# Raw tokens transposed and projected with centred weights, the reciprocal deviation applied along the columns afterwards

### What is the reference?

```python
def _layernorm(x, axis=-1, eps=1e-05):
    m = jnp.mean(x, axis=axis, keepdims=True)
    v = jnp.var(x, axis=axis, keepdims=True)
    return (x - m) / jnp.sqrt(v + eps)
...
x = L0_attn_x
# attention: q = n @ Wq.T; k, v = split(n @ Wkv.T); softmax(causal(q k^T / sqrt(8))) v; @ Wo.T
x = x + _L0_attn_ref(_layernorm(x, axis=-1), L0_attn_Wq, L0_attn_Wkv, L0_attn_Wo)
# feed-forward: fp4_linear(silu(fp4_linear(x, w_gate)) * fp4_linear(x, w_up), w_down)
x = x + _L0_ffn_ref(_layernorm(x, axis=-1), L0_ffn_w_gate, L0_ffn_w_up, L0_ffn_w_down)
return x
```

### What does the change do?

The tokens are transposed and projected raw. A matrix `centring` (identity less 1/128) is multiplied into the three projection weights once, which takes the mean out. The reciprocal deviation is turned into a row of factors over all partitions by a product of its broadcast column with the identity (step "rows"), and DVE multiplies it in (step "scale"): behind the projection for q and chunks 0 and 1 (`LATE`), between transpose and projection for chunks 2 and 3. Normalising on DVE and ACT, and the shift on GpSimd, are gone. Chunk 0 heads the loads on the SP queue, and the own tokens follow the weights on the ACT queue. Only three rows of ones are set, for one pair by DVE and for the other seven by a DMA; the products read 99 rows instead of 128, and only those three rows of `QP` are cleared. All orders are made anew with other ranks, and scores may hold two PSUM banks, not three.

```diff
-ONES_BY_VEC = 3
+DEPTH = MAX_ROW + 3
-NORM_ON_ACT = (2, 3)
-ACT_LOADS = (1,)
+LATE = ('q', 0, 1)
+ACT_LOADS = ("q",)
-BANK_SHARE = {"score": 3, "prob": 5}
+BANK_SHARE = {"score": 2, "prob": 5}
-PATIENCE = {"pe": 0.1, "act": 0.49, "vec": 0.05, "pool": 0.01, "sp": 0.89, "dma": 0.0}
-RANK = {"score": -2.84, "max": -13.01, "ffn": 6.56, "weights": 31.96, "own": 4.35, "setup": (-15.24, -15.75, -14.29, -7.74, -7.50),
-        "proj_v": 36.73, "pv_lag": -0.66}
+PATIENCE = {"pe": 0.2, "act": 0.24, "vec": 0.05, "pool": 0.24, "sp": 1.03, "dma": 0.0}
+RANK = {"score": -3.91, "max": -27.05, "ffn": 3.17, "weights": 1.72, "own": 1.28, "setup": (-20.99, -14.77, -13.15, -12.38, -12.18),
+        "proj_v": 10.14, "pv_lag": -0.56}
...
# SP
+                elif kind == "ones":
+                    sp.wait_ge(ones_set, 1)
+                    sp.dma_start(KP[MAX_ROW:DEPTH, 1:PAIRS],
+                                 KP[MAX_ROW:DEPTH, 0:1].broadcast_to([DEPTH - MAX_ROW, PAIRS - 1, N])).then_inc(ones_spread, 16)
# GpSimd
+            nc.gpsimd.tensor_scalar(centring[:], ident[:], 1.0 / D, None, ALU.subtract).then_inc(centring_done, 1)
+            nc.gpsimd.memset(QP[MAX_ROW:DEPTH].rearrange("p a h i -> p (a h i)").bitcast(U32), 0).then_inc(qp_cleared, 1)
-                    nc.gpsimd.memset(QP[:].rearrange("p a h i -> p (a h i)").bitcast(U32), 0).then_inc(qp_cleared, 1)
# ACT
-                    nc.scalar.copy(KP[MAX_ROW:P, ONES_BY_VEC:PAIRS].bitcast(F32),
-                                   KP[MAX_ROW:P, 0:1].bitcast(F32).broadcast_to([P - MAX_ROW, PAIRS - ONES_BY_VEC, N // 2])
-                                   ).then_inc(ones_copied, 1)
-                        nc.scalar.activation(xn[:, n, t], x_sb[:, b, t], ACT.Identity, bias=shift[:, n, t:t + 1],
-                                             scale=rstd[:, n, t:t + 1]).then_inc(xn_done["act"], 1)
+                    if b in LATE:
+                        nc.scalar.copy(qk_rest[:, slot], ps[:, bank]).then_inc(shared_drained["act"], 1)
+                        continue
# DVE
+            nc.vector.memset(KP[MAX_ROW:DEPTH, 0].bitcast(U32), 0x3F803F80).then_inc(ones_set, 1)
-                        nc.vector.tensor_scalar(xn[:, n, t], tokens[:, t], mean_var[:, n, t, 0:1], rstd[:, n, t:t + 1],
-                                                ALU.subtract, ALU.mult).then_inc(xn_done["vec"], 1)
+                        data = qk_rest[:, n] if b in LATE else xn_T[:, n]
+                        nc.vector.tensor_tensor(data, data, factor, ALU.mult).then_inc(shared_drained["vec"], 1)
# PE
-                            mm = pe.transpose(bank[:, t * P:(t + 1) * P], xn[:, block_no(a[0]), t], ident[:])
+                            mm = pe.transpose(bank[:, t * P:(t + 1) * P], tokens, ident[:])
+                    elif kind == "rows":
+                        n = block_no(a[0])
+                        pe.wait_ge(rstd_done, n + 1)
+                        for t in range(block_tiles(a[0])):
+                            mm = pe.matmul(bank[:, t * P:(t + 1) * P], rstd[:, n, t:t + 1].broadcast_to([P, P]), ident[:],
+                                           start=True, stop=True)
+                    elif kind == "w_c":
+                        mm = pe.matmul(bank[:, 0:3 * D], centring[:], wa[:, 1:1 + 3 * D], start=True, stop=True)
-                                           KP[:, 2 * g + k, k0:k0 + w], start=(col == 0), stop=True, skip_group_check=True)
+                                           KP[0:DEPTH, 2 * g + k, k0:k0 + w], start=(col == 0), stop=True, skip_group_check=True)
```

More of the change, by code:

```diff
@@ L192, in whole_in_bank @@
 def whole_in_bank(b):
-    return b in SPLIT_ON_VEC[1:]
+    return b in SPLIT_ON_VEC and b not in LATE
 def stages(step):
@@ L220, in stages @@
         return (("sp", DMA_US) if spread_queue(*a) == "sync" else ("pool", POOL_DMA_US)), ("dma", SPREAD_US)
[L221 to L222 removed]
+    if kind == "proj_v":
+        return ("pe", 0.87), ("act", 1.3 if a[0] in LATE else 0.5)
+    if kind == "rows":
+        return ("pe", 0.11 * block_tiles(a[0])),
+    if kind == "scale":
+        return ("vec", 0.65 if a[0] != "q" else 0.7),
     if kind == "ln_stats":
@@ L249, in drained_by @@
         return ("rest_1", step[1]), "vec"
-    if step[0] in ("score", "out_T", "out_proj", "gate_up", "down") or step == ("proj", "q"):
+    if step[0] == "rows":
+        return ("scale", step[1]), "vec"
+    if step[0] in ("score", "out_T", "out_proj", "gate_up", "down"):
         return step, "vec"
@@ L263, in needs @@
         return after("load_w", by="act")
-    if kind == "ones":
-        return [need for c in ACT_LOADS for need in after("load", c, by="act")]
+    if kind == "load" and eng == "sp" and a[0] > 0:
+        return after("load", a[0] - 1, by="sp")
+    if kind == "ones" and eng == "sp":
+        return after("load", CHUNKS - 1, by="sp")
     if kind == "load_wf" and eng == "sp":
@@ L268, in needs @@
     if kind == "ln_stats":
-        return after("load", a[0], extra=LOAD_LATENCY) + (after("ln_norm", SETUPS[block_no(a[0]) - 2])
-                                                         if block_no(a[0]) >= 2 else [])
+        return after("load", a[0], extra=LOAD_LATENCY)
+    if kind == "x_T":
+        return after("load", a[0], extra=LOAD_LATENCY) if eng == "pe" else []
+    if kind == "scale":
+        return after("rows", a[0]) + after("proj" if a[0] in LATE else "x_T", a[0])
+    if kind == "w_c":
+        return after("load_w", extra=LOAD_LATENCY) if eng == "pe" else []
     if kind == "proj_v" and eng == "act":
-        return after("part_2", a[0])
-    if kind == "proj" and a[0] == "q" and eng == "pe":
-        return after("x_T", "q") + after("load_w", extra=LOAD_LATENCY)
+        return after("ln_rstd", a[0]) if a[0] in LATE else []
+    if kind in ("proj", "proj_v") and eng == "pe":
+        return after("x_T" if a[0] in LATE else "scale", a[0]) + after("w_c")
     if kind == "counts" and a[0] == 0:
@@ L281, in needs @@
         part = (Q_PARTS if b == "q" else K_PARTS)[r]
-        first = ("part_1" if b == "q" else "proj", b)
+        first = ("part_1" if b in LATE else "proj", b)
         part_there = [(first, "act", 0.0)] if part == 0 else after(("part_2", "part_3")[part - 1], b)
-        return part_there + (after("qp_zero") if b == "q" else [])
+        return part_there
     if kind == "score" and eng == "pe":
         blocks = ["q", bank_chunk(score_banks(UNITS[a[0]][0])[a[1]])]
-        return after("ones") + [need for b in blocks for r, _ in spreads(b) for need in after("spread", b, r, extra=DMA_LATENCY)]
+        return after("ones", extra=DMA_LATENCY) + [need for b in blocks for r, _ in spreads(b) for need in after("spread", b, r, extra=DMA_LATENCY)]
     if kind == "max" and eng == "vec":
@@ L350, in all_steps @@
 def all_steps():
-    steps = [(kind, b) for kind in ("load", "ln_stats", "ln_rstd", "ln_norm", "x_T", "proj", "rest_1", "part_2", "part_3")
+    steps = [(kind, b) for kind in ("load", "ln_stats", "ln_rstd", "rows", "scale", "x_T", "proj", "rest_1", "part_2", "part_3")
              for b in SETUPS]
@@ L354, in all_steps @@
     steps += [("warm", *w) for w in WARM_STEPS]
-    steps += [("wo",), ("x_c",), ("qp_zero",), ("ones",), ("load_w",), ("load_wf",), ("part_1", "q"), ("w_T", 0), ("w_T", 1), ("wd_T",)]
+    steps += [("wo",), ("x_c",), ("ones",), ("load_w",), ("load_wf",), ("w_c",), *(("part_1", b) for b in LATE), ("w_T", 0), ("w_T", 1), ("wd_T",)]
     steps += [("spread", b, r) for part in range(3) for b in SETUPS for r, p in spreads(b) if p == part]
@@ L398, in rank @@
         return 1000.0
-    if kind in ("load_w", "qp_zero", "ones"):
-        return RANK["setup"][0] - 1.0
+    if kind == "load":
+        return -1000.0 + block_no(a[0])
+    if kind == "ones":
+        return RANK["setup"][-1]
+    if kind in ("load_w", "w_c"):
+        return -1500.0 if kind == "load_w" else RANK["setup"][0] - 1.0
     if kind in ("wo", "x_c"):
@@ L424, in make_orders @@
         fixed.append([s for s in steps if s[0] == kind])
+    fixed.append([("part_1" if b in LATE else "proj", b) for b in SETUPS])
     for chain in fixed:
@@ L492, in make_orders @@
                 to_reduce.append(step)
-        if task in frees:
-            user = frees[task]
+        for user in frees.get(task, ()):
             free_at[bank_of[user]] = ends[task] + LATENCY
@@ L600, in bass_preln_attention_fp4_ffn @@
         ps = ctx.enter_context(nc.psum_tensor("ps", [P, 8, CHUNK], F32))
-        wq, wk, wv, wo, wo_centred = (wa[:, 1 + i * D:1 + (i + 1) * D] for i in range(5))
+        wo, wo_centred = (wa[:, 1 + i * D:1 + (i + 1) * D] for i in (3, 4))
+        wq, wk, wv = (w_c[:, i * D:(i + 1) * D] for i in range(3))
         wo_both = wa[:, 1 + 3 * D:1 + 5 * D]
@@ L783, in _ @@
                 kind, *a = step
-                if kind == "load" and a[0] == "q":
-                    sp.dma_start(x_q[:, :, 0], x_own).then_inc(xq_loaded, 16)
-                elif kind == "load":
```

(28 more changed lines are left out.)

129 lines of the change are left out of this document (66 added, 63 removed).

### What did one profiled run look like?

The page is one execution under the profiler, slowest core; times in us unless marked ns, Lnnn a source line. Parts: engine busy times, 40 slices in busy tenths (PEclk is TensorE's granted clock), DMA queues, the critical chain, the costliest instruction groups (busy, mean ns, idle before and its releaser), DMA issues.

```text
span 113.0 us, 5328 instructions; the slowest of 8 cores (107.6 to 113.0 us)
## 1 busy us (share of the span) xinstructions
PE 103.0 (91%) x2229; PEld 71.9 (64%) x2229; DVE 86.4 (76%) x269; ACT 69.8 (62%) x159; POOL 62.7 (55%) x178
## 2 busy tenths in 40 slices
PE   2945999999999999997989999999899898969986
PEld 1413567645634687767666899778659775737673
DVE  4648897867898988999879999799558101799951
ACT  4961236897732789747597888867959964503040
POOL 7419928839688489854400611430869999134500
PEclk9997699999999999999999999999999999999999
DMA  1984042886467000000000000000000000000001
GB/s 49 210 280 175 0 133 61 259 197 199 134 195 227 4 6 9 0 6 6 0 6 6 6 6 0 6 9 0 9 6 6 0 6 0 6 0 0 0 3 46
DMA packets 5335, 6.41 MB, mean 57 GB/s; under 512 B 640, under 2 KB 4352, under 8 KB 5312
## 3 DMA queue, kind: packets, MB, share of 16 engines
q1 hardware_dynamic: 4736, 4.77, 14.8%
q0 software_dynamic: 288, 0.79, 2.3%
q10 hardware_dynamic: 288, 0.52, 1.7%
HBM read 2.02 MB, written 0.13 MB: 19 GB/s over the span
## 4 chain that ended last, share of the span: by engine, by line
PE 70%; DVE 9%; ACT 7%; DMA 6%; issue 4%; POOL 2%; ACTq 0%; POOLq 0%
PE ps L1211 14%; PE ps L1169 14%; PE ps L1190 13%; PE ps L1137 9%; DMA x_q<-x_own 6%; PE ps L1232 4%; PE ps L1175 3%; PE ps L1238 3%; ACT probs L929 3%; PE ps L1226 2%; PE ps L1247 2%; PE ps L1243 2%; ACT xn L942 1%; PE ps L1268 1%; PE ps L1283 1%
## 5 line engine op out<-in xcount | busy, mean ns | idle before, releaser
L929 ACT ACTIVATE probs<-ps 128x512 f32<-128x512 f32 (+3 forms) x96 | 39.4, 508 | 8.2 <-PE ps L1190 7.8
L1028 DVE TENSOR_REDUCE part_max<-ps 128x1 f32<-128x512 f32 x64 | 39.7, 680 | 2.2 <-PE ps L1175 1.2
L1211 PE MATMUL ps<-probs,V 128*9 128x128 f32 (+7 forms) x768 | 29.9, 241 | 0.9 <-issue 0.9
L1190 PE MATMUL ps<-QP,KP 128*32 128x256 bf16 (+7 forms) x768 | 29.3, 242 | 0.1
L1169 PE MATMUL ps<-KP,QP 128*32 128x512 bf16 (+1 forms) x320 | 28.4, 360 | 0.0
L1137 PE MATMUL ps<-ident_b 128*128 128x384 bf16 x119 | 25.5, 360 | 2.0 <-POOL ident_b L821 2.0
L1211 PEld LDWEIGHTS ps<-probs,V 128*9 128x9 f32 x768 | 20.2, 90 | 3.9 <-issue 1.7
L1190 PEld LDWEIGHTS ps<-QP,KP 128*32 128x32 bf16 x768 | 18.9, 96 | 4.1 <-issue 1.0
L852 POOL TENSOR_SCALAR_AFFINE_SELECT probs<-probs 128x64 f32<-128x64 f32 x64 | 15.0, 255 | 10.6 <-ACT probs L929 9.8
L1137 PEld LDWEIGHTS ps<-ident_b 128*128 128x128 bf16 x119 | 12.6, 108 | 12.1 <-issue 5.1
L1169 PEld LDWEIGHTS ps<-KP,QP 128*32 128x32 bf16 x320 | 9.7, 95 | 4.0 <-issue 2.1
(11 more groups left out here) (115 smaller groups left out, 152.7 us busy)
## 6 DMA issues: line engine op xcount, KB each, us to landing
KP<-parts SPq DMA_DIRECT2D x19, 128.0 KB, 2.9
x_sb<-x_keys SPq DMA_DIRECT2D x3, 256.0 KB, 6.7
QP<-parts SPq DMA_DIRECT2D x5, 128.0 KB, 2.8
KP<-parts POOLq DMA_DIRECT2D x5, 128.0 KB, 2.9
wgu_in<-w_gate_up SPq DMA_DIRECT2D x1, 384.0 KB, 6.8
wa<-w_attn ACTq DMA_DIRECT2D x1, 256.5 KB, 3.4
x_sb<-x_keys ACTq DMA_DIRECT2D x1, 256.0 KB, 5.8
wd_in<-w_down SPq DMA_DIRECT2D x1, 176.0 KB, 7.5
```

Source lines behind the costliest of these rows:

```text
L929: nc.scalar.activation(probs[:, i % P_RING, 0:n], ps[:, bank_of[step], 0:n], ACT.Exp).then_inc(prob_done, 1)
L1028: ins = nc.vector.tensor_reduce(part_max[:, u, r, slot:slot + 1], filled_bank, AX_X, ALU.max)
L1190: mm = pe.matmul(tile[c:c + GROUP, k * w:(k + 1) * w], KP[:, 2 * g + k, kt * P + c:kt * P + c + GROUP], QP[:, 2 * g + k, :, subs.start * S ...
L1211: mm = pe.matmul(ps[GROUP * h:GROUP * h + DH + 1, ACC_BANK, P - n:P], V1[:, kt, g * QUAD + h, :], probs[:, i % P_RING, h * n:(h + 1) * n], ...
```

### What were the times without the change?

| what | value |
|---|---|
| time, median of 3 runs | 114.68 us |
| time of the profiled execution | 114.96 us |
| its span on the slowest core | 113.0 us (cores 107.6 to 113.0) |
| busy: PE, DVE, ACT, POOL | 103.0, 86.4, 69.8, 62.7 us |
| load of the own tokens, issued to landed | 0.79 to 7.18 us |
| statistics of chunk 0 on DVE start | 9.75 us |
| rows of ones on ACT (32 rows, five of eight pairs) | 4.46 us, from 2.98 |
| dummy products of PE (line 1137) | 25.5 us, 119 of them, 55 in the first 30 us |

### What was predicted before the run?

TensorE was taken to bound the kernel once scores run; 3 us from a shorter chain and 1.5 to 3 us from loads and freed engines start scores 5 us earlier, 4 us kept: 110.5 us, range 107.5 to 114.0 us.

### Faster or slower?

New time over old: 1.019, so slower.

The changed kernel takes 116.72 us (median of 10 runs, 116.15 to 118.42), the kernel before 114.68 us beside it. The ratio is 1.019, with a 95% interval of 1.015 to 1.024: slower by 1.9%, where 110.5 us was predicted. The profiled execution took 116.15 us, its span 114.0 us on core 6.

What follows compares the result with a forecast made beforehand.

Steps and rivals of the forecast that it cites:

- TensorE limits the kernel once the scores run: Score stretch from 35 to 95 us: TensorE busy for 57.31 of 60 us with real work, DVE 46.82, ACT 45.89.
- The change takes nothing from that work, and the tail from 95 us is untouched: From the scores to the end: TensorE's work stays as it is, so only an earlier start can bring a gain.
- The start hangs on q and chunk 0, at 26.77 us: Setup: first score, at 26.77 us, depends on q and chunk 0; it was to come at about 21.5 us.
- Chunk 0's statistics need not wait for q's: Setup: with chunk 0's load first, its statistics start without q's; part of a 1.5 to 3 us gain.
- From the reciprocal deviation of chunk 0 to its first key part going out, 5.4 us become 2.5: Setup chain of chunk 0: only factor row, one multiplication and a cast remain behind the deviation, saving 3 us.
- Loading chunk 0 first and freeing ACT and DVE bring 1.5 to 3 us: Setup: earlier load, ACT freed of the ones and DVE of part of its memsets, worth 1.5 to 3 us.
- One of five microseconds is given back, for setup among the first scores and 3 us of factor rows: First scores: displaced setup and about 3 us of TensorE factor rows leave 4 us of the 5 gained.
- The strongest way to the other side: displaced setup and two score banks make TensorE wait for DVE, 116.5 us: First units: TensorE's waiting outweighs the earlier start, giving 116.5 us; slower by over 2% had 0.11.

### Why was the prediction wrong?

**The main cause.** The remade order moved the first half's feed-forward products in among the value products, where TensorE has no time to spare, and the start that was to pay for more than that came only in part. The first score was expected at 21.5 us, 5 us earlier, and stood at 24.6 us on the slowest core (before 26.7) and at 24.4 us on the mean of the eight cores (before 24.3). From the first value product to the last copy of the accumulator to SBUF ("last drain") a core took 58.2 instead of 55.2 us, and the part behind it, the tail, became only 1.0 us shorter (all as means). On the slowest core that makes 2.1 us gained at the start, 0.6 lost up to the first value product, 3.1 lost up to the last drain, and 0.6 got back behind it: 1.0 us more, where 4 us less were predicted.

Point by point:

- *TensorE limits the kernel once the scores run.* This held: 58.2 of 60 us busy from 35 to 95 us, against 57.3 before.
- *The change takes nothing from that work, and the tail from 95 us is untouched.* This step failed, and it costs the most. Two of the new ranks draw feed-forward and weight steps forward. As means over the cores, TensorE's feed-forward products and transposes, those of the weights included, take 5.2 us of the stretch from first value product to last drain (before 1.1) and 3.4 us of the tail (before 7.1); drawing just these two ranks forward in the kernel before brought 5.1 us of them into the stretch and made it 64.1 us long, before 55.9. TensorE is busy in that stretch for 56.3 us instead of 52.7 and idle for 1.9 instead of 2.4. In the tail it has time left: 52 dummy products run there in both kernels, 9.3 us on core 4. So the stretch grew by 3.0 us and the tail shrank by 1.0 only.
- *The start hangs on q and chunk 0, at 26.77 us.* This step failed for the start. The 26.77 us are one core's. Its own tokens landed late (7.18 us, the median core began their statistics at 5.4 us), and its clock was low; over the cores the median was 23.9 us. In the changed kernel no core's first score came later than 24.8 us, and that alone is the 2.1 us gained; what evened the cores out was not tried. And on that core, as on core 6, the chain before the first score went through the normalising of chunk 3 on ACT (20.67 to 22.32 us there) and the transposes behind it in TensorE's list, not through chunk 0's spreads, which had landed at a median of 22.4 us. The row of core 7 that gives its clock away (us; busy time of TensorE, its weight loads, DVE, ACT, GpSimd; granted clock, DMA share, GB/s): TensorE was busy for 3.42 us of 6 and the granted clock was 0.73, so a part of the stretch ran at 1.2 GHz.

```profile
7.00:13.00 6.00, 3.42 (x12) 1.97 (x12) 4.82 (x26) 0.81 (x2) 4.59 (x13) 0.73 0.48 168
```

- *Chunk 0's statistics need not wait for q's.* They did. Chunk 0's tokens landed 2.7 us earlier (5.0 us, before 7.7), but DVE's fixed list has q's statistics ahead of chunk 0's, and q's tokens came 2.2 us later: chunk 0's deviation was there at 12.0 us instead of 10.8 (medians).
- *From the reciprocal deviation of chunk 0 to its first key part going out, 5.4 us become 2.5.* The 5.4 us were counted from the normalising at 13.14 us; the deviation itself was ready at 12.57 us on that core, which makes 5.9. On core 6 it was 4.4 us before and 4.0 (GpSimd's queue) to 5.1 us (SP's) after. The durations were nearly right, except the row of factors: eight instructions, 1.05 us, where four transposes took 0.60. What was missing is the waiting in lists. The factors were ready at 13.67 us, multiplied at 13.78, but cast only at 15.15 us, behind a copy of chunk 2 and the second part of q on ACT; and SP sent q's spreads until 17.1 us. The Trainium skill says on the page "PSUM — Partial Sum Buffer", section "Engine vs sequencer instructions", that ScalarE, VectorE and GpSimd have strictly first-in-first-out queues and that TensorE's products start in program order; the trace agrees, as each of these steps ran only when those ahead of it in its list were through.
- *Loading chunk 0 first and freeing ACT and DVE bring 1.5 to 3 us.* As medians over the cores they brought nothing: the spread of chunk 0's third part, the last one that the first score needs, left at 20.0 us instead of 18.0. With the loads alone put back as they were, chunk 0's deviation came 1.4 us earlier, that spread only 0.3 us and the first score 0.6 us, and the time did not move measurably (ratio to the kernel before 1.026, interval 1.017 to 1.036). Factor rows take 3.8 us of TensorE ahead of the first score, and those of chunk 2 stand behind the value projections of chunks 0 and 1; DVE's list has the multiplication of chunk 2, which needs them, ahead of chunk 0's third part. The trace shows this as the chain that released the first score; an exchange of just these two DVE steps was not tried, so that this place in the list holds the start is argued and not shown. With the old loads and without the dummy products ahead of the first score it moved by another 0.1 us, and with three spreads fewer on top by 0.6 us, so neither TensorE's dummies nor the DMA queue held it alone.
- *One of five microseconds is given back, for setup among the first scores and 3 us of factor rows.* Factor rows took 4.9 us of TensorE, and from first score to first value product the kernel took 12.9 instead of 12.3 us. So the part that was priced cost 0.6 us; what cost 3.0 us was the feed-forward part, which was not priced.
- *The strongest way to the other side: displaced setup and two score banks make TensorE wait for DVE, 116.5 us.* That is near the measured 116.7 us by luck. TensorE was busy for all of the 8 us from 27 to 35, and idle for less of the following stretch than before. It did not wait longer, it had more to do.

**Structure or order?** The order alone moves this work. These rows are of core 4 of four kernels: kernel before, changed kernel, changed kernel with the old ranks, kernel before with the new ranks (first the stretch from about the first value product to about the last drain, then the tail; columns as above).

```profile
36.00:92.00 56.00, 52.98 (x1842) 41.68 (x1831) 43.28 (x109) 43.59 (x112) 31.46 (x111) 1.00 0.02 5
92.00:110.00 18.00, 15.66 (x100) 11.09 (x100) 12.91 (x64) 4.02 (x11) 5.42 (x13) 1.00 0.03 9
...
37.00:95.00 58.00, 56.31 (x1863) 43.77 (x1852) 47.92 (x126) 46.04 (x116) 34.95 (x118) 1.00 0.02 6
95.00:113.00 18.00, 13.37 (x77) 8.15 (x77) 9.21 (x47) 2.35 (x7) 1.29 (x4) 1.00 0.02 5
...
40.00:96.00 56.00, 53.61 (x1800) 40.52 (x1791) 41.08 (x107) 42.68 (x110) 29.95 (x105) 1.00 0.02 5
96.00:115.00 19.00, 15.55 (x98) 10.78 (x97) 12.95 (x64) 4.19 (x12) 4.31 (x10) 1.00 0.03 8
...
36.00:96.00 60.00, 57.15 (x1825) 43.72 (x1824) 48.33 (x122) 45.55 (x114) 36.03 (x117) 1.00 0.02 5
96.00:115.00 19.00, 13.93 (x125) 8.60 (x113) 9.20 (x47) 2.35 (x7) 1.29 (x4) 1.00 0.02 5
```

With the old ranks the changed kernel has the old stretch and the old tail (55.3 and 18.9 us); with the new ranks the kernel before has a stretch of 60.4 us and a tail of 18.0 us, and with only the ranks of feed-forward and weights made new, 64.1 us and a ratio of 1.087. So that the order lengthens the stretch is shown. The whole time depends on both together: the old structure takes 1.035 times the time with the new ranks (1.025 to 1.044); the new structure takes 1.019 with the new ranks and 1.047 with the old ones, as its first value product then comes at 40.7 us. Under the new ranks the new structure comes out ahead, under the old ones far behind.

What taking the displacement away would bring in the changed kernel stays open. With feed-forward and quantising held back until the attention was through, the stretch took 55.1 us instead of 58.1, but the tail grew from 17.8 to 20.7 us and the ratio stayed at 1.016 (1.004 to 1.028). That tail is 1.8 us longer than the 18.9 us of the kernel before, and with feed-forward held back and steps of the end moved as well it was 21.5 us, with first-half products at the very end. Two score banks instead of three were only tried together with the ranks.

**What the clock took.** In the changed kernel three of eight cores fell to 1.2 GHz for 3.4 us around 98 us, after TensorE had waited there, and their tails are 18.2 us instead of 17.8: 0.4 us of the slowest core's time.

### What carries over to other kernels?

A shorter chain of arithmetic gains nothing where each engine runs a fixed list: follow the chain back from the step that is to start earlier (here the first score) and ask of every hop what stands ahead of it in its list, before adding up durations. The slowest core sets the time, but look at all cores before reading a start from it: its loads or its clock may be its own affair. Ask also what a remade order moves into the stretch where the limiting engine is full: work from a tail in which that engine runs dummies costs more there than it saves behind (3.0 us against 1.0). When a change comes with a remade order, time the old structure with the new order as well: here that alone was 3.5%, more than the whole measured difference.

### What did the runs show of the hardware?

- An f32 product of 128 columns shows as two instructions (36 for 18 tiles, 275 ns each as the median), a transpose of the same tile as one: four tiles took 1.05 and 0.60 us.
- Fills do not get cheaper with fewer partitions: 0.91 us for 32 rows and for 3 rows of 1024 words on DVE, 1.80 us for 128 rows and for 3 rows of 2048 words on GpSimd. The rows of ones and the clearing of `QP` saved no fill time by being cut to three rows.
- A 128 KB spread took 2.2 to 4.4 us from issue to landing in the kernel before, and one took 4.97 us, with the old loads and no dummies at the start, where the 16 DMA engines were busy for 0.9 to 1.0 of the time at some 240 GB/s. By the fit in the Trainium skill, page "DMA: Bandwidth & Descriptors", section "Anatomy of one DMA — SWDGE (gpsimd) path" (2.0 us and bytes over 436e3), an estimate for 128 KB is 2.3 us. The page gives it for GpSimd's queue; the quickest spreads on GpSimd's queue agree (2.24 us), and so do those on SP's (2.22 us), while in the crowd one took up to 5.1 us in the changed kernel.
- Dummy products that TensorE's list does not need for its order may still pay: without those ahead of the first score TensorE was idle from 20 to 24 us, and the clock stood at half (0.50) from 24 us on. The first score came no later, the first value product at 39.2 instead of 36.9 us.
